# TensorE's order in a language-model tower with product-key experts: up projections, sort keys and down projections moved

## The diff under test

All eight pieces of `dense_up` stand at the end of TensorE's `head`, behind the key halves; before, pieces 4 to 7 stood in the `tail`, behind `token_mix`. In the `tail`, `scores` is in two parts with `mix` of step 10 between them, and `turn_sort_keys` stands ahead of `dense_down` of pieces 0 to 3. In the `head`, `dense_down` of pieces 4 to 7 is in two parts, behind `mixed(1)` and behind `chunks`, and `dense_gates` of batch 0 stands behind the first two heads of `attend`. ScalarE's `dense_acts` and VectorE's `gate` of batch 0 move to match. SyncE and GpSimd are as before.

```diff
@@ -560,10 +560,11 @@
                                        rot_sb[:, half, :], start=True, stop=True)
                     mm.then_inc(rot_in_psum.sem, 1)
 
-            def scores(it):
-                pe.wait_ge(kT_ready.sem, kT_ready.at(it, 1))
-                pe.wait_ge(abs_taken.sem, abs_taken.at(it, TILES))
-                for n in range(HEADS):
+            def scores(it, heads):
+                if heads[0] == 0:
+                    pe.wait_ge(kT_ready.sem, kT_ready.at(it, 1))
+                    pe.wait_ge(abs_taken.sem, abs_taken.at(it, TILES))
+                for n in heads:
                     if n >= 4:
 
                         pe.wait_ge(weights_ready.sem, weights_ready.at(it, n - 3))
@@ -730,20 +731,18 @@
                                        start=True, stop=True)
                 mm.then_inc(gates_in_psum.sem, 1)
 
-            def dense_up(k, p, which):
+            def dense_up(k, p):
 
                 it = 2 * k + p
-                for n in which:
-                    if n == 0:
-                        pe.wait_ge(gated.sem, gated.at(it, BATCHES))
+                pe.wait_ge(gated.sem, gated.at(it, BATCHES))
+                for n in range(PIECES):
                     w = piece(k, p, PIECES + n)
                     for c in range(PIECE):
                         mm = pe.matmul(ps_dense[0][:, 0:P], acts[:, PIECE * n + c, :], w[:, c, :],
                                        start=(n == 0 and c == 0), stop=(n == PIECES - 1 and c == PIECE - 1))
                     mm.then_inc(stream_free.sem, 1)
-                if which[-1] == PIECES - 1:
-                    pe.wait_ge(stream_free.sem, stream_free.at(it, 2 * PIECES) + STREAM)
-                    pe.sem_inc(dense_in_psum.sem, 1)
+                pe.wait_ge(stream_free.sem, stream_free.at(it, 2 * PIECES) + STREAM)
+                pe.sem_inc(dense_in_psum.sem, 1)
 
             def head(k, p, tower=True, dense=True, steps=range(PER_ITER), first=False):
 
@@ -753,16 +752,18 @@
                     if j in steps:
                         mix(*step_at(k, p, j))
 
-                if dense:
-                    dense_down(k, p, range(PIECES // 2, PIECES))
                 mixed(1)
+                if dense:
+                    dense_down(k, p, range(4, 6))
                 mixed(2)
                 if tower:
                     chunks(it + 1)
                 if dense:
+                    dense_down(k, p, range(6, PIECES))
+                if tower:
+                    attend(it + 1, range(0, 2))
+                if dense:
                     dense_gates(k, p, 0)
-                if tower:
-                    attend(it + 1, range(0, 2))
                 mixed(3)
                 if tower:
                     attend(it + 1, range(2, 4))
@@ -801,7 +802,7 @@
                     halves(it + 1, range(4, HEADS))
                 mixed(7)
                 if dense:
-                    dense_up(k, p, range(0, PIECES // 2))
+                    dense_up(k, p)
 
             def tail(k, p, tower=True, coming=True, dense=True, steps=range(PER_ITER), later=range(AHEAD), first=False):
 
@@ -814,8 +815,6 @@
 
                 if tower:
                     token_mix(it + 2)
-                if dense:
-                    dense_up(k, p, range(PIECES // 2, PIECES))
                 if tower:
                     turn(it + 2, 1, xhat)
                 mixed(8)
@@ -824,14 +823,16 @@
                 if tower:
                     queries_keys(it + 2)
                 mixed(9)
+                if tower:
+                    scores(it + 2, range(0, 4))
                 mixed(10)
                 if tower:
-                    scores(it + 2)
+                    scores(it + 2, range(4, HEADS))
                 mixed(11)
+                if tower:
+                    turn_sort_keys(it + 2)
                 if coming:
-                    dense_down(*after, range(0, PIECES // 2), first=first)
-                if tower:
-                    turn_sort_keys(it + 2)
+                    dense_down(*after, range(0, 4), first=first)
                 if 0 in later:
                     mix(*step_at(*after, 0))
 
@@ -989,11 +990,12 @@
                 bent(2)
                 scaled_rows(1)
                 if dense:
-                    dense_acts(k, p, range(PIECES, 2 * PIECES))
+                    dense_acts(k, p, range(8, 12))
                     spread(k, p, 0)
                 scaled_rows(2)
                 bent(3)
                 if dense:
+                    dense_acts(k, p, range(12, 2 * PIECES))
                     spread(k, p, 1)
                 scaled_rows(3)
                 if dense:
@@ -1504,8 +1506,6 @@
                     hot(k, p, 1)
                 if tower:
                     chunks(it + 1)
-                if dense:
-                    gate(k, p, 0)
                 valued(3)
 
                 def picks(heads):
@@ -1515,6 +1515,7 @@
 
                 picks(range(0, 2))
                 if dense:
+                    gate(k, p, 0)
                     hot(k, p, 2)
                 picks(range(2, 4))
                 dotted(4)
```

More of the change, by code:

```diff
@@ L754, in mixed @@
                         mix(*step_at(k, p, j))
+                mixed(1)
                 if dense:
-                    dense_down(k, p, range(PIECES // 2, PIECES))
-                mixed(1)
+                    dense_down(k, p, range(4, 6))
                 mixed(2)
@@ L762, in head @@
                 if dense:
-                    dense_gates(k, p, 0)
+                    dense_down(k, p, range(6, PIECES))
                 if tower:
                     attend(it + 1, range(0, 2))
+                if dense:
+                    dense_gates(k, p, 0)
                 mixed(3)
@@ L826, in tail @@
                 mixed(9)
+                if tower:
+                    scores(it + 2, range(0, 4))
                 mixed(10)
                 if tower:
-                    scores(it + 2)
+                    scores(it + 2, range(4, HEADS))
                 mixed(11)
-                if coming:
-                    dense_down(*after, range(0, PIECES // 2), first=first)
                 if tower:
                     turn_sort_keys(it + 2)
+                if coming:
+                    dense_down(*after, range(0, 4), first=first)
                 if 0 in later:
```

## The program it belongs to

```python
h = tower(x)                                  # feed-forward of layer 0, hashed attention and feed-forward of layer 1
h = h + linear_attention(layernorm(h))
q = layernorm(h).reshape(-1, 128)
s, idx = top_k(sub_scores(q @ Wq.T + bq, keys), 8)      # two halves of the key, 128 each, 8 heads
indices, gates = best 8 of the pairs for each head, softmax   # 64 experts of 16384 for each token
a = gelu(einsum('nd,nhkd->nhk', q, w_down_embed[indices])) * gates
h = h + einsum('nhk,nhkd->nd', a, w_up_embed[indices])
```

## The kernel as it stood

| what | value |
|---|---|
| time, median of 3 runs | 12467.56 us (12455.59 to 12470.83) |
| profiled execution | 12447.26 us, span 12445.5 us |
| PE busy | 9240.3 us (74%) |
| DVE busy | 9345.0 us (75%) |
| ACT busy | 5338.6 us (43%) |
| POOL busy | 6372.1 us (51%) |
| chain that ended last, by engine | PE 42%, DVE 27%, issue 10%, ACT 9%, DVEq 5%, POOL 3%, DMA 3% |
| mean granted TensorE clock | 0.833 of full speed |

### Its profile

How to read it: one execution, slowest core, us unless ns; L and a number is a source line. 1 busy time by engine, 2 the same in 40 slices (tenths; PEclk the granted TensorE clock), 3 DMA queues, 4 the chain that set the end, 5 groups by cost and what they waited for, 6 DMA issues and landing times.

```text
span 12445.5 us, 207619 instructions
## 1 busy us (share of the span) xinstructions
PE 9240.3 (74%) x61134; PEld 7768.1 (62%) x61134; DVE 9345.0 (75%) x39494; ACT 5338.6 (43%) x14826; POOL 6372.1 (51%) x6281
## 2 busy tenths in 40 slices
PE   5777777777777777777777777777777777777776
PEld 3666666666666666666666666666666666666666
DVE  6777777777777778777777787777777777777775
ACT  2444444444444443444434444444444444443444
POOL 1555455554554554545545555455455554554556
PEclk7888888888888888888888888888888888888887
DMA  1334334333343343333433434334334343343334
GB/s 46 108 111 123 102 115 120 103 118 108 107 123 103 114 121 101 116 106 112 123 102 113 118 100 122 104 113 121 103 115 117 106 118 102 115 121 103 114 113 124
DMA packets 469470, 1377.66 MB, mean 111 GB/s; under 512 B 119793, under 2 KB 137970, under 8 KB 468210
## 3 DMA queue, kind: packets, MB, share of 16 engines
q0 software_dynamic: 299584, 816.19, 23.8%
q1 hardware_dynamic: 168626, 546.49, 13.4%
HBM read 1353.82 MB, written 8.39 MB: 109 GB/s over the span
## 4 chain that ended last, share of the span: by engine, by line
PE 42%; DVE 27%; issue 10%; ACT 9%; DVEq 5%; POOL 3%; DMA 3%; SPq 0%; ACTq 0%; POOLq 0%
PE ps_mix L680 9%; PE ps_dense L713 6%; ACT ring L953 5%; PE ps_dense L729 5%; PE ps_dense L741 4%; DVE half_i L1335 4%; DVEq L1097 3%; POOL ring L463 3%; PE ps_wide L525 3%; DVE half_s L1330 2%; PE ps_wide L602 2%; DVE ring L1463 2%; ACT gate_second L973 2%; PE ps_wide L532 2%; DMA ring<-table,x_index 1%
## 5 line engine op out<-in xcount | busy, mean ns | idle before, releaser
L463 POOL DMA_INDIRECT ring<-table,x_index x6144 | 6246.8, 1017 | 5916.5 <-PE ps_mix L680 4093.6
L680 PE MATMUL ps_mix<-ring,cst 128*128 128x128 f32 x12288 | 1921.8, 323 | 665.0 <-ACT ring L953 644.5
L680 PEld LDWEIGHTS ps_mix<-ring,cst 128*128 128x128 f32 x12288 | 1808.7, 233 | 833.4 <-ACT ring L953 710.1
L953 ACT ACTIVATE ring<-ring,value 128x128 f32<-128x128 f32 x6144 | 1871.2, 388 | 679.8 <-DVE value L1470 670.6
L1463 DVE SCALAR_TENSOR_TENSOR ring<-ring,x_expert 128x128 f32<-128x128 f32 x6144 | 1368.3, 286 | 153.5 <-DMA ring<-table,x_index 143.6
L729 PE MATMUL ps_dense<-one_first,gate_second 64*128 64x64 f32 x16384 | 1159.1, 298 | 265.4 <-DVE acts L1442 241.3
L729 PEld LDWEIGHTS ps_dense<-one_first,gate_second 64*128 64x128 f32 x16384 | 1084.9, 209 | 412.7 <-issue 217.2
L713 PE MATMUL ps_dense<-zT,stream 128*128 128x128 f32 x8192 | 1135.8, 297 | 204.6 <-PE ps_dense L713 101.4
L973 ACT ACTIVATE gate_second<-hot_second,pick_gate 128x128 f32<-128x128 bf16 x4096 | 1245.0, 388 | 0.0
L713 PEld LDWEIGHTS ps_dense<-zT,stream 128*128 128x128 f32 x8192 | 1053.7, 208 | 285.5 <-ACT acts L962 179.5
L602 PE MATMUL ps_wide<-masked_v,weights 128*128 128x272 f32 x4096 | 1136.4, 437 | 70.1 <-DVE masked_v L1268 67.4
(11 more groups left out here) (227 smaller groups left out, 14096.2 us busy)
## 6 DMA issues: line engine op xcount, KB each, us to landing
stream<-downT SPq DMA_DIRECT2D x512, 512.0 KB, 4.9
stream<-up SPq DMA_DIRECT2D x512, 512.0 KB, 5.5
ring<-table,x_index POOLq DMA_INDIRECT x6144, 2.8
out<-out_rows SPq DMA_DIRECT2D x128, 64.0 KB, 2.8
emb_rows<-emb,ids_now POOLq DMA_INDIRECT x128, 3.3
w_sb<-w POOLq DMA_DIRECT2D x2, 512.0 KB, 6.0
acts<-wq POOLq DMA_DIRECT2D x1, 512.0 KB, 7.9
acts<-keysT POOLq DMA_DIRECT2D x1, 512.0 KB, 8.6
```

The source lines that it names most:

```text
L463: pool.indirect_dma_start(out=ring[:, n % RING, s, :, :].rearrange("p a d -> p (a d)"), out_offset=None, in_=table, in_offset=bass.Indirec ...
L680: mm = pe.matmul(ps_mix[:, slot_of(n), :], ident, ring[:, n % RING, s, 1, :], start=(part == 0 and s == 0), stop=(part == STEPS // SLOTS - ...
L953: ins = act.activation(ring[:, n % RING, s, 1, :], ring[:, n % RING, s, 1, :], ACT.Copy, scale=value[:, n % RING, s:s + 1])
```

## Forecast, written ahead of the run

The prediction took a loop of short dependent steps between TensorE, VectorE, ScalarE and the gathers as the bound, no engine full. 32 x (10.9 - 3.5) = +237 us, less about 30 us, gave 12,675 us, range 12,530 to 12,830.

## Measured

New time over old: 1.0203, so slower.

The changed kernel took 12716.25 us (median of 3 runs, 12712.4 to 12724.03) against 12467.56 us before: a ratio of 1.0203, 95% interval 1.018 to 1.0226. It is slower by 249 us, or 7.8 us for each of the 32 pairs of iterations.

What follows compares the result with a forecast made beforehand.

Steps and rivals of the forecast that it cites:

- p = 1 gets about 10.9 us longer: Up pieces ahead of token mixing, p = 1: feed-forward (7.0 us) and normalisation (3.9 us) come behind the wait, about 10.9 us more.
- p = 0 gets about 3.5 us shorter: Second half of up projections (7.31 us), p = 0: moved into TensorE's idle time, the path gets about 3.5 us shorter.
- The sort keys turned first: Sort keys turned before the down projections: a 7.44 us wait goes, most of it becoming a wait for a gather.
- The 30 us that were taken off the sum: About 30 us off the sum, for iterations in which the earlier sort keys do shorten the path.
- The down projections in three parts: Down projections split in three parts: taken as plus or minus 1 us.
- The rival, in which 5 us of the sort keys' wait are gained in all iterations: Gathers bind less; 5 us gained in all 64 iterations, 320 us, about 12,385 us; chance of over 0.2% faster 0.12.

## Afterwards

### Why the prediction was right

The main cause of the slower time is that the orders of two queues no longer fit together. Iterations come in pairs, p = 0 and p = 1, and each streams eight pieces of rows for the up projections. In iterations with p = 1 SyncE issues the up pieces 4 to 7 behind the store of an output tile, and VectorE finishes that tile only after it has started on the next sequence. The change puts the token mixing (the first feed-forward of the next sequence) behind these pieces in TensorE's queue. TensorE then waits 19.8 us for the pieces in each such iteration (3.8 us before), and the whole tower of the next sequence waits with it. With that store alone issued behind the pieces, the changed kernel took 12141.2 us in place of 12716.25; with the up projections alone moved, the kernel before took 12704.81 us in place of 12450.73.

Why a store can hold four loads: in the trace of the changed kernel SyncE's queue has the loads 0.47 us behind the store, and the store 0.2 us behind the end of the rows that it waits for. The Trainium skill, "DMA: Bandwidth & Descriptors", section "Anatomy of one DMA — SWDGE (gpsimd) path", says that DMA engines do not wait on semaphores and any wait happens on the issuing sequencer before dispatch; this trace agrees, with nothing in SyncE's queue behind the waiting store until it was released at 6047.91.

Point by point, as the prediction put it:

- *p = 1 gets about 10.9 us longer, by the feed-forward and the normalisation that used to run beside the wait.* The mechanism was right: in the means of the traces the late pieces ended at the same place of the iteration in both kernels (55.5 and 55.4 us behind the turn of `z`, the transposition that starts the experts' query), and the token mixing and the normalisation then came behind them, so that the transposition behind the token mixing came 9.0 us later. The term was sized too long: the token mixing took 7.0 us in the kernel before, but 5.3 us from its turn at 6062.31 to the sums at 6067.6 in the changed kernel, since TensorE's clock was up (last section); the normalisation took 3.8 us as forecast. The whole iteration grew by 10.1 us (195.9 to 206.0), because the stretch up to `chunks` (the start of the hashed attention) grew by 1.3 us too, which the forecast had put at nothing; the cause of that was not tried. That 10.1 lies so near to 10.9 is in part luck.
- *p = 0 gets about 3.5 us shorter.* The mechanism was right, the size of the iteration's gain was not. The turn behind the token mixing came 4.0 us earlier: 2.8 us because the pieces no longer stand in front of it, 1.9 us because the token mixing took 5.4 us in place of 7.3, which the forecast did not count, less 0.7 us by which the token mixing started later. But the iteration was shorter by 1.5 us only (187.8 to 186.3). Of the rest, 0.8 us went to the stretch from that turn to the queries and keys; most of the remainder lies between those and `chunks`, where VectorE's products with the gathered rows (the dots) wait for gathers. That this part is due to the gathers was not tried by itself.
- *The sort keys turned first take away a wait, but most of it turns into a wait for the gather.* Right, and by the time all of it: with the up projections as before and every other part of the change in place, the kernel took 12464.97 us against 12450.73. A wait of 522.1 us for the keys went, the wait for gathered rows grew by 432 us, and the time didn't fall. The 30 us that were taken off the sum for it did not show (a gain of that size could only hide behind an equal loss from the split scores or the down projections, which were not tried apart); without them the sum would have been 12,705 us, nearer to the 12,716 us measured.
- *The down projections in three parts are worth plus or minus 1 us.* Within that: in the traces the first heads of attention start 0.8 to 1.2 us later behind `chunks`, but the whole stretch from `chunks` to the turn of `z` changed by 0.3 us or less (68.4 and 68.5 to 68.6 and 68.2).
- *The rival, in which 5 us of the sort keys' wait are gained in all iterations,* fell with the same run, in which that wait went and the time stayed. The trace of the changed kernel has VectorE idle for 6.80 us at the dots right behind the four rounds of thresholds that now start early. DVE of the kernel after:

```profile
6112.83 0.22 DVE L1253 SCALAR_TENSOR_TENSOR probe<-count,cst,lower 96x1 f32<-96x1 f32 x1
6119.84 0.35 DVE L1465 SCALAR_TENSOR_TENSOR ring<-ring,x_expert 128x128 f32<-128x128 f32 x1 [6.80 <-DMA ring<-table,x_index]
```

The sum was 32 x (10.9 - 3.5) - 30 = 207 us; by the iterations of the traces it is 32 x (10.1 - 1.5) = 275 us, by the medians 249 us. Its errors went in part against each other: the loss with p = 1 was put 26 us too high, the gain with p = 0 64 us too high, and the 30 us for the sort keys were taken off for nothing.

### What to carry to other kernels

Before work that needs a streamed load is moved ahead in one engine's queue, look in the queue that issues the load for what stands ahead of it, and when that is released; here a mean wait of a few us that appeared in half of the iterations (36 waits in 64) was the sign of such a release. Where an earlier result only meets the next wait, as the sort keys did at the gathers, the waits change their names and the time stays. An order that is slower as written can be the faster one once the other queue follows it: here the new order with the store behind the loads is 2.5% faster than the kernel before, and 1.6% faster than the old order with the store behind the loads.

### What the runs showed of the hardware that was not expected

Where TensorE's idle time lies decides which work is slow. The granted clock of stretches of the kernel after (us, busy time of PE, PEld, DVE, ACT, POOL, then the clock as a share of 2.4 GHz, DMA share, GB/s): pieces 0 to 3, the wait, pieces 4 to 7, the token mixing of p = 1:

```profile
6025.00:6032.30 7.30, 7.30 (x66) 7.13 (x64) 6.91 (x64) 0.31 (x1) 4.91 (x5) 1.00 0.25 73
6033.00:6052.00 19.00, 0.00 (x0) 0.00 (x0) 14.77 (x59) 0.00 (x0) 3.10 (x3) 0.60 0.23 70
6052.20:6062.00 9.80, 9.79 (x64) 9.62 (x64) 0.00 (x0) 0.00 (x0) 0.00 (x0) 0.74 0.75 240
6062.30:6067.60 5.30, 4.48 (x26) 3.50 (x26) 0.00 (x0) 3.65 (x8) 0.00 (x0) 1.00 0.50 187
```

The same for the token mixing of p = 1 in the kernel before:

```profile
6303.40:6310.30 6.90, 6.16 (x26) 4.77 (x26) 6.42 (x37) 3.62 (x7) 0.00 (x0) 0.69 0.07 14
```

In the kernel before, the token mixing came behind an idle time of 10.2 us and ran at a mean clock of 0.69, between the levels of 1.2 and 2.4 GHz; in the kernel after it came behind the pieces and ran at 1.00, at 2.4 GHz, and the same 26 matmuls took 4.48 us of busy time in place of 6.16. The price of the idle time stayed with the pieces behind it: they took 9.81 us at a mean clock of 0.74, where the late pieces of p = 1 took 9.04 us in the kernel before and pieces 0 to 3, at 1.00, took 7.31. The Trainium skill, "TensorE: Matmul & The Clock Gate", section "What's actually happening", has the array at 1.2 GHz after idle time and at 2.4 GHz after busy time; these rows agree. Work put ahead of a short dependent chain can thus pay part of its own cost, where its data is there: with p = 0, where the pieces waited 1.1 us, the token mixing behind them took 5.4 us in place of 7.3.
